# Attention A: the transposed keys are moved by four transfers, one for each score group

## What was changed

The move of a tile's keys becomes four transfers, one for each of the four transposed parts, each issued when its own part has been copied, with a semaphore for each part. TensorE waits for both engines' copies and for the first transfer at slot 0, and for the others at slots 4, 8 and 12. The copies of a later tile wait for the transfer of their own part.

```diff
-        k_T_moved = [sem(f"k_T_moved{p}") for p in range(2)]
+        k_T_moved = [sem(f"k_T_moved{n}") for n in range(4)]
...
-            def move_k(j, p, h):
-
-                wait(sp, t_by_act, 2 * j + 2)
-                wait(sp, t_by_dve, 2 * j + 2)
-                wait(sp, s_done, 16 * (j - 1))
-                sp.dma_start(k_T[0:64, p, :, :].bitcast(F32),
-                             qk_T[64:P, p, :, :, :].rearrange("p e c r -> p e (c r)").bitcast(F32))\
-                    .then_inc(k_T_moved[p], 16)
+            def move_k(j, p, n):
+
+                wait(sp, t_by_dve if n % 2 else t_by_act, 2 * j + 1 + n // 2)
+                if n == 0:
+                    wait(sp, s_done, 16 * (j - 1))
+                sp.dma_start(k_T[0:64, p, :, n * P:(n + 1) * P].bitcast(F32),
+                             qk_T[64:P, p, :, 4 * n:4 * n + 4, :].rearrange("p e c r -> p e (c r)").bitcast(F32))\
+                    .then_inc(k_T_moved[n], 16)
...
-                move_k(i + 1, 1 - p, h + p)
+                for n in range(4):
+                    move_k(i + 1, 1 - p, n)
...
-                wait(act, k_T_moved[p], 16 * ((j - p) // 2) if isinstance(j, int) else k_moves(j, p))
+                wait(act, k_T_moved[n], 16 * (j - 1))
...
-                wait(dve, k_T_moved[p], 16 * (j // 2) if isinstance(j, int) else 8 * (j - p))
+                wait(dve, k_T_moved[n], 16 * (j - 1))
...
                     if s == 0:
-                        wait(pe, k_T_moved[p], 8 * (i - p) + 16)
+                        wait(pe, t_by_act, 2 * (i + 1))
+                        wait(pe, t_by_dve, 2 * (i + 1))
+                    if s % 4 == 0:
+                        wait(pe, k_T_moved[s // 4], 16 * (i + 1))
                     scores(i, p, s // 4, s % 4)
```

More of the change, by code:

```diff
@@ L251, in _ @@
             store_v(1, 1, 0)
-            move_k(0, 0, 0)
+            for n in range(4):
+                move_k(0, 0, n)
             load_raw(0, 0, 0)
@@ L413, in copy_o_T @@
                     .then_inc(o_T_ready, 1)
-            def k_moves(j, p):
-                return 8 * (j - p)
             copy_xn_T(0, 0, 0)
```

## The computation

```python
Q = (X @ Wq + bq).reshape(N, heads, L, dh) * scale      # N=8, heads=16, L=512, dh=16
K = (X @ Wk + bk).reshape(N, heads, L, dh) * scale
V = (X @ Wv + bv).reshape(N, heads, L, dh)
scores = einsum('neax,nebx->neab', Q, K)
A = softmax(scores, axis=2)                             # rows over the keys
Out = einsum('neab,neax->neax', A, V).reshape(N, L, H)  # V is scaled by the row sums of A over b
x = x + Out @ Wo + bo
```

## Baseline

| | us |
|---|---|
| time before, median of 3 runs | 2557.48 (2557.43 to 2561.3) |
| the profiled execution's own time | 2558.86 |
| its span | 2557.1 |
| first and last start of a score product (attention A) | 39.5 and 556.6 |
| score products L574: busy, idle just before them | 249.9, 59.6 |
| exponentials L399: busy, idle just before them | 351.2, 83.6 |
| maxima L471: busy, idle just before them | 335.2, 61.8 |

### Its profile

How to read it: one execution, slowest core, us unless ns; L and a number is a source line. 1 busy time by engine, 2 the same in 40 slices (tenths; PEclk the granted TensorE clock), 3 DMA queues, 4 the chain that set the end, 5 groups by cost and what they waited for, 6 DMA issues and landing times. The chain is left out here.

```text
span 2557.1 us, 61307 instructions
## 1 busy us (share of the span) xinstructions
PE 2296.3 (90%) x16896; PEld 1782.6 (70%) x16897; DVE 1599.6 (63%) x3935; ACT 1344.3 (53%) x2931; POOL 1128.2 (44%) x1249
## 2 busy tenths in 40 slices
PE   5888888877996999995799999998997998799998
PEld 2444444437885888883577777777775887688887
DVE  4888888864543444454688887887885453344444
ACT  3888888864221222231677777777775422222222
POOL 4777666664172333335233333332333336233333
PEclk8999999995998999997899999999998699899999
DMA  4777777764146454334211111111112235554432
GB/s 121 193 196 197 197 193 192 193 182 148 55 164 221 103 147 103 56 54 125 84 41 45 45 45 36 43 43 46 42 39 85 90 109 178 164 149 101 103 54 43
DMA packets 225583, 282.76 MB, mean 111 GB/s; under 512 B 25506, under 2 KB 188834, under 8 KB 219170
## 3 DMA queue, kind: packets, MB, share of 16 engines
q1 hardware_dynamic: 178658, 226.24, 29.9%
q0 software_dynamic: 26880, 35.93, 8.2%
q10 hardware_dynamic: 19872, 18.38, 2.8%
HBM read 135.74 MB, written 110.39 MB: 96 GB/s over the span
## 5 line engine op out<-in xcount | busy, mean ns | idle before, releaser
L1130 DVE CUSTOM_DVE_ANT_0 ab_e_t<-ab_s,ab_toep 128x512 f32<-128x512 f32 x512 | 347.2, 689 | 133.6 <-PE ab_s L1284 132.7
L399 ACT ACTIVATE aa_e_t<-aa_s,aa_neg_max 128x512 f32<-128x512 f32 x512 | 351.2, 706 | 83.6 <-DVE aa_neg_max L471 80.8
L1863 ACT ACTIVATE f_gate<-f_bank 128x512 f32<-128x512 f32 x208 | 124.4, 598 | 490.6 <-PE f_bank L2218 354.7
L1040 ACT ACTIVATE ab_e_t<-ab_e_t,ab_neg_max 128x512 f32<-128x512 f32 x512 | 363.4, 721 | 26.0 <-DVE ab_neg_max L1130 26.0
L471 DVE TENSOR_REDUCE aa_neg_max<-aa_s 128x1 f32<-128x512 f32 x512 | 335.2, 685 | 61.8 <-PE aa_s L574 58.0
L1292 PE MATMUL ab_et<-ab_ident_r,ab_e_t 128*128 128x128 f32 x2048 | 318.9, 278 | 22.4 <-DVE ab_e_T L1140 19.1
L2218 PE MATMUL f_bank<-f_ring,f_x_T_high 128*128 x1152 | 332.7, 411 | 2.4 <-ACT f_x_T_high L1873 2.1
L574 PE MATMUL aa_s<-aa_qk_T,aa_k_T 128*128 128x512 f32 x512 | 249.9, 521 | 59.6 <-DMA aa_k_T<-aa_qk_T 45.4
L966 POOL TENSOR_SCALAR ab_parts<-ab_qk 128x512 fp32r<-128x512 f32 x68 | 100.5, 1496 | 449.8 <-DVE ab_qk L1108 449.7
L1292 PEld LDWEIGHTS ab_et<-ab_ident_r,ab_e_t 128*128 128x128 f32 x2048 | 231.1, 141 | 92.5 <-ACT ab_e_t L1040 41.8
L2112 DVE TENSOR_TENSOR f_hid_T_low<-f_bank,f_hid_T_high 128x512 fp32r<-128x512 f32 x144 | 99.6, 692 | 299.5 <-ACT f_hid_T_high L1879 299.5
(11 more groups left out here) (225 smaller groups left out, 4802.2 us busy)
## 6 DMA issues: line engine op xcount, KB each, us to landing
f_ring<-experts_up SPq DMA_DIRECT2D x16, 2048.0 KB, 8.7
f_x_t<-slot_rows ACTq DMA_DIRECT2D x138, 130.0 KB, 2.2
aa_k_T<-aa_qk_T SPq DMA_DIRECT2D x33, 512.0 KB
ab_q_apart<-ab_q_T SPq DMA_DIRECT2D x66, 256.0 KB, 3.8
slot_rows<-aa_blank SPq DMA_DIRECT2D x64, 260.0 KB, 3.4
experts_up<-aa_w_split SPq DMA_DIRECT2D x32, 512.0 KB, 3.7
f_ring<-experts_down SPq DMA_DIRECT2D x16, 1024.0 KB, 11.3
aa_w_raw<-in_L_ffn_We SPq DMA_DIRECT2D x33, 256.0 KB, 4.3
```

What stands on the lines that cost most here:

```text
L399: nc.scalar.activation(e_t[:, g, e, :], S[e][:], ACT.Exp, bias=shift, scale=-1.0, accum_out=den[:, g, e:e + 1]).then_inc(exp_done, 1)
L1040: nc.scalar.activation(e_t[:, q, :], e_t[:, q, :], ACT.Exp, bias=neg_max[:, q:q + 1], scale=-1.0)\
L1130: nc.vector.tensor_tensor_reduce(out=e_t[:, s % 8, :], in0=S[(k * 16 + s) % 3][:], in1=toep[:, s, at:at + SEQ], scale=1.0, scalar=3.0e38, ...
```

## Expected

Attention A was taken as bound by a TensorE, VectorE, ScalarE chain stopped each step by the keys' transfer. 0.74 us over 32 steps is 24 us; less about 0.1 us a step leaves 20 us: 2537 us, range 2527 to 2554.

## Measured

The edit saved 1.2% of the run time.

The kernel takes 2527.84 us (median of 4 runs, 2525.64 to 2529.91), against 2559.39 us for the kernel before, measured beside it (2557.43 to 2561.43). The ratio is 0.9878, with a 95% interval of 0.9865 to 0.989: 1.2% faster, about 31 us. The kernel before is itself uncertain by 1 to 2 us: its median was 2557.48 us ahead of the prediction, 2559.39 us here, and 2557.89 us over the 8 runs beside the experiments, so the gain is about 30 to 31 us.

A forecast was written before the change was run, and what follows sets the result against it.

The forecast's parts named there:

- What bound the stage: Attention A: a chain through TensorE, VectorE and ScalarE, none full, stops each step for the keys' move; 32 waits, 45.4 us.
- Issued early and small, so there in time: First group's keys at slot 0: issued about 307.7, 128 KB landing in 2.1 us, over 3 us before TensorE is free.
- A step gains 0.74 us, not the 1.33 us of the wait: Each attention A step moves forward by VectorE's 0.74 us idle time, the smallest; over 32 steps 24 us.
- Less 0.1 us a step for the added waits on TensorE and gain given back: Estimated deduction in each attention A step, for TensorE's queue waits and later parts giving back gain; leaves 20 us.
- The start and the end, counted as steps like the others: All 32 steps of attention A, first and last included, were put at the same gain of 0.74 us.
- The way to a slower kernel, many small rows on a busy queue: 512-byte rows fill DMA queues 70.6% busy; later transfers land late, steps grow 0.3 us, near 2567 us; slower: chance 0.09.

## Review

### Why the prediction was right, and where its size was off

The prediction was 2537 us, from a gain of 20 us; measured were 2527.84 us and a gain of 30 to 31 us. That is inside the stated range of 2527 to 2554 us, but less than 1 us from its lower end: the mechanism was right and the size a third too small.

- **What bound the stage: right.** I had said that each step of attention A stopped for one transfer, the move of the next tile's keys, which could be issued only after the last of four copies. TensorE waited for it 32 times, 45.4 us in all; with the change it waits once, 1.6 us. That this overlap is the main cause of the gain was shown by undoing it: with the four transfers kept, but all issued after the last copy and all waited for at the step's first score product, the kernel took 2567.33 us, with 31 waits of 50.3 us, slower than before by 0.39%.
- **Issued early and small, so there in time: right, and one of the two would do for the loop's wait.** I had reckoned with an issue at 307.7 and a landing in 2.1 us; they were about 307.0 (in a step that began 0.6 us earlier) and 2.4 us. With the issue put back behind the last copy alone, TensorE did not wait in the loop and the kernel took 2535.71 us. With the issue early but all four waited for at the step's first score product, it took 2531.44 us, with the same step of 15.47 us.
- **A step gains 0.74 us, not the 1.33 us of the wait: right.** VectorE, which was busy with the old step's last maxima, had only 0.74 us of idle time to give. The step went from 16.24 to 15.47 us, 0.77 us.
- **Less 0.1 us a step for the added waits on TensorE and gain given back: wrong.** Nothing had to be taken off. With the rounding to 20 us that was 4 us of the miss.
- **The start and the end, counted as steps like the others: too small.** Before the first score product the new tile's keys are all that TensorE waits for. It idled 5.20 us for them before, 1.57 us after, and the first score product starts 3.7 us earlier; I had put 0.74 us. The first three steps together became 3.1 us shorter, and the last tile's chain, from the last score product to the last addition of attention A, 1.5 us (15.9 to 14.4 us). What makes the first three steps and the last tile gain more than the others was not tested.
- **The way to a slower kernel, many small rows on a busy queue: the cost exists, but it lands where nobody waits.** A single transfer in rows of 512 bytes, all else as before, took 2580.75 us, 23 us more than before. It lengthened the one wait that counted, by about 0.4 us a step, and in every fourth step TensorE's granted clock fell from 1.00 to 0.50 for about 3 us, which made these steps 1.4 us longer. I had named another mechanism, transfers behind the keys landing late; in that run they landed as before (the load of the values in 2.1 us). With the change the first quarter lands more than 3 us before its use, and TensorE waits for no quarter in the loop.

As a sum for the span: 3.7 us at the start; 24.0 us between the first and the last score product, of which 28 steps give 21.5 us and the first three 3.1 us, while the last tile takes 0.6 us longer; 1.5 us in its chain behind; and 0.2 us given back in the rest. That is 28.9 us. The timed medians differ by 30 to 31 us; the interval of the ratio (28 to 35 us) holds both.

### What to carry to other kernels

Where one transfer gathers the results of several producers and one consumer waits for it, look at how long the consumer's idle time is and at how much of it the engines behind it could use. Here the smaller (0.74 of 1.33 us) was the gain per step, 0.77 us, and the start of the loop gave 3.7 us once. Cutting the transfer paid only through what it overlapped: four transfers issued together and waited for together were slower than one (2567.33 against 2557.89 us). To issue each piece when its own producer is done, or to wait for each piece where it is used, each took away the wait by itself.

### What the runs showed of the hardware

A wait that is a few tenths longer can cost nearly twice itself: the single transfer in 512-byte rows landed about 0.4 us later, and the mean step was 0.75 us longer. With 1.2 to 1.35 us of idle time at most boundaries of the steps (1.4 to 1.9 us at the first three), TensorE kept its full clock through the loop; with 1.6 to 1.8 us (the single transfer in 512-byte rows) every fourth step had a stretch of about 3 us at granted 0.50, and was 1.4 us longer. With four late transfers and 1.4 to 1.6 us of idle time the clock stayed at 1.00. That the clock falls because of the longer idle time is inferred from these three runs; why it falls at one boundary of four, and not at the single one of 1.9 us before, was not found. The Trainium skill, in "TensorE: Matmul & The Clock Gate", section "Part 1: The HAM clock gate (the "warmup" mystery)", says that the clock is throttled by default and that activity releases it. The trace of the kernel before agrees in so far as the clock stood at 1.00 from 46 to 560 us, where TensorE was busy 457 of 514 us, and at 0.50 from 565 to 600 us, where it was busy 15.5 of 35 us; what it does by default no run shows.

Rows of 512 bytes instead of 8 KB made the 512 KB move slower only by about 0.4 us: the product starts 4.85 us after the issue instead of 4.47 us. The Trainium skill, "DMA: Bandwidth & Descriptors", section "Specifications", gives 512 bytes as the least transfer for line rate. The trace agrees in so far as rows of that size cost less than a tenth; no run here has smaller rows or reads the line rate itself.

Behind a single large transfer SyncE's issues took longer. Behind the 512 KB move, the second load of expert weights took 1.72 us to issue (1.63 us with the 512-byte rows, medians both); behind four moves of 128 KB it took 0.34 us, with the change and with all four issued late. These weights, 128 KB, also landed later behind the single move: the median is 4.1 us against 2.4 us. Before, on the timeline:

```profile
310.39 0.56 SPq L195 DMA_DIRECT2D aa_k_T<-aa_qk_T  x1
311.21 0.36 SPq L224 DMA_DIRECT2D aa_w_raw<-in_L_ffn_We  x1
311.77 1.72 SPq L225 DMA_DIRECT2D aa_w_raw<-in_L_ffn_We  x1
```

After:

```profile
310.58 0.34 SPq L224 DMA_DIRECT2D aa_w_raw<-in_L_ffn_We  x1
...
311.16 0.34 SPq L225 DMA_DIRECT2D aa_w_raw<-in_L_ffn_We  x1
```

SyncE's issues behind the keys were not on the path here: with all four late they were as short and the kernel was slower than before. No run isolates why the issue takes longer.
